# Position rows added to h by GpSimd in SBUF instead of by TensorE in PSUM

## The diff under test

GpSimd adds the position rows to both tiles of a pair in SBUF, behind ScalarE's copies and ahead of the step's other GpSimd work; `y_product` loses its product with the identity. What reads h afterwards waits for the new semaphore. Two in place of three scatters stand ahead of `scale`.

```diff
@@ scale (GpSimd)
                     pool.wait_ge(s_norm, p + 3)
+                    pool.wait_ge(s_placed_rows, q + 1)
@@ GpSimd
+            def add_position_rows(p):
+
+                pool.wait_ge(s_h2, 2 * p + 2)
+                nc.gpsimd.tensor_tensor(h[:, 2 * p:2 * p + 2, :], h[:, 2 * p:2 * p + 2, :],
+                                        pos_bias[:, 2 * p // B:2 * p // B + 1, :].to_broadcast([P, 2, DX]), ALU.add)\
+                    .then_inc(s_placed_rows, 1)
+
             def sequence(p, a, half):
+                if live(p - 1):
+                    add_position_rows(p - 1)
                 if live(p - 3):
                     weigh(p - 3, 1 - a)
-                    scatter(p - 3, 1 - a, last=3, changed=p + 2 if live(p + 2) else None)
+                    scatter(p - 3, 1 - a, last=2, changed=p + 2 if live(p + 2) else None)
                 elif live(p + 2):
                     change_of(p + 2, a)
                 if p == 1:
                     make_padding()
                 scale(p, a)
                 if live(p - 3):
-                    scatter(p - 3, 1 - a, first=3)
+                    scatter(p - 3, 1 - a, first=2)
...
             scatter(q, q % 2)
+            early.until(2)
+            add_position_rows(SEQS - 1)
             early.until(3)
@@ normalize_second (ScalarE)
                 act.wait_ge(s_shift, p + 1)
+                act.wait_ge(s_placed_rows, p + 1)
@@ second_stats (VectorE)
-                dve.wait_ge(s_h2, 2 * p + 2)
+                dve.wait_ge(s_placed_rows, p + 1)
@@ y_product (TensorE)
-                nc.tensor.matmul(ps_oy[:, 0:DX], idn, pos_bias[:, t // B, :], start=True, stop=False)
-                nc.tensor.matmul(ps_oy[:, 0:DX], one_hot[:, t // 2 % HOTS, at:at + P], table[:, :], start=False, stop=False)
+                nc.tensor.matmul(ps_oy[:, 0:DX], one_hot[:, t // 2 % HOTS, at:at + P], table[:, :], start=True, stop=False)
```

More of the change, by code:

```diff
@@ L439, in lm_tower_kernel @@
         s_mom2 = sem("moments2_ready")
+        s_placed_rows = sem("position_rows_added")
         s_xhat2 = sem("xhat2_ready")
```

## The computation

```python
h = concat([pos_table[positions], nest_table[nesting], seg_table[segments]], -1) @ W
a = layernorm(h)
q, k, v = split(a @ w_qkv.T)                 # 8 heads of 64, chunks of 128 tokens
qp, kp = exp(q*s @ proj.T - max), exp(k @ proj.T - max)
o = (qp @ (kp.T @ v)) / (qp @ kp.sum + 1e-4)
h = h + o @ w_out.T + b_out                  # this h is what the change touches
gates = softmax(layernorm(h) @ Wg + bg)      # 8 experts, the best two
h = h + sum_over_top2(weight * expert_ffn(layernorm(h)))
```

## Baseline

| what | before |
| --- | --- |
| time, median of 3 runs | 348.35 us (347.7 to 348.86) |
| time of the profiled execution | 347.81 us |
| its span | 346.0 us |
| TensorE busy | 323.1 us (93%) |
| VectorE busy | 293.0 us (85%) |
| ScalarE busy | 243.4 us (70%) |
| GpSimd busy | 210.7 us (61%) |
| chain that ended last | TensorE 62%, GpSimd 17%, issue 8% |

### Profiler output for the unedited kernel

The page is one execution under the profiler, slowest core; times in us unless marked ns, Lnnn a source line. Parts: engine busy times, 40 slices in busy tenths (PEclk is TensorE's granted clock), DMA queues, the critical chain, the costliest instruction groups (busy, mean ns, idle before and its releaser), DMA issues.

```text
span 346.0 us, 11107 instructions
## 1 busy us (share of the span) xinstructions
PE 323.1 (93%) x3011; PEld 288.3 (83%) x3011; DVE 293.0 (85%) x1140; ACT 243.4 (70%) x744; POOL 210.7 (61%) x376
## 2 busy tenths in 40 slices
PE   7975999999999999999997999999989999999982
PEld 2652788888878888888786998999989999999972
DVE  6757799999988999999996688889888777778986
ACT  1633678888986888899885767777666767677630
POOL 8012152678886888888787567778877545545520
PEclk9995899999999999999999999999999999999998
DMA  6056637000101000110112341334553222227758
GB/s 171 15 168 189 184 90 184 10 29 35 36 30 36 28 29 28 36 37 28 37 36 64 63 84 52 90 85 90 109 118 100 75 81 65 83 70 221 248 164 250
DMA packets 33279, 30.68 MB, mean 89 GB/s; under 512 B 4845, under 2 KB 27464, under 8 KB 33224
## 3 DMA queue, kind: packets, MB, share of 16 engines
q1 hardware_dynamic: 25848, 18.90, 21.9%
q0 software_dynamic: 4224, 9.25, 7.8%
q10 hardware_dynamic: 3152, 1.89, 1.9%
HBM read 16.50 MB, written 13.52 MB: 87 GB/s over the span
## 4 chain that ended last, share of the span: by engine, by line
PE 62%; POOL 17%; issue 8%; DMA 5%; DVE 3%; ACT 2%; SPq 1%; POOLq 0%; DVEq 0%; ACTq 0%
PE ps_v L1838 9%; PE ps_oy L1838 8%; PE ps_out L1828 7%; POOL slots_dram L757 7%; PE ps_q L1828 6%; PE ps_out L1743 5%; PE ps_oy L1761 4%; PE ps_qT L1731 3%; POOL rstd L713 3%; DMA y_dram<-heads_out,place 2%; PE ps_qT L1722 2%; PE ps_oy L1752 2%; PE ps_ln L1820 2%; PE ps_k L1828 2%; POOL rows L736 2%
## 5 line engine op out<-in xcount | busy, mean ns | idle before, releaser
L784 POOL DMA_INDIRECT y_dram<-heads_out,place x68 | 69.1, 1016 | 42.6 <-ACT heads_out L931 32.3
L757 POOL DMA_INDIRECT slots_dram<-rows,row_id x64 | 65.1, 1016 | 20.9 <-issue 20.6
L922 ACT ACTIVATE k_prime<-ps_q,b_T 128x128 f32<-128x128 f32 x108 | 31.7, 365 | 17.1 <-PE ps_q L1828 16.9
L922 ACT ACTIVATE k_prime<-ps_out,b_T 128x128 f32<-128x128 f32 x105 | 30.8, 365 | 16.7 <-PE ps_out L1828 16.0
L1838 PE MATMUL ps_v<-w_tile,k_prime 128*128 128x128 f32 x288 | 38.6, 277 | 3.6 <-issue 1.9
L1838 PEld LDWEIGHTS ps_v<-w_tile,k_prime 128*128 128x128 f32 x288 | 35.0, 192 | 4.8 <-issue 3.5
L1838 PE MATMUL ps_oy<-w_tile,k_prime 128*128 128x128 f32 x280 | 37.3, 276 | 0.7 <-issue 0.7
L1743 PE MATMUL ps_out<-context,qT 128*128 128x130 f32 x256 | 37.3, 289 | 0.4 <-ACT context L879 0.4
L1828 PE MATMUL ps_out<-sT,w_tile 128*128 128x128 f32 x280 | 37.0, 276 | 0.0
L1761 PE MATMUL ps_oy<-out_w,oT 128*128 128x136 f32 x256 | 36.5, 286 | 0.0
L1354 DVE COPY w_tile<-w_all 128x640 f32 x71 | 35.1, 495 | 0.2 <-issue 0.2
(11 more groups left out here) (297 smaller groups left out, 859.6 us busy)
## 6 DMA issues: line engine op xcount, KB each, us to landing
qkv_rows<-slots_dram SPq DMA_DIRECT2D x71, 73.0 KB
y_sum<-y_dram SPq DMA_DIRECT2D x14, 256.0 KB, 3.7
w_all<-in_L_ffn_W SPq DMA_DIRECT2D x1, 2048.0 KB, 13.8
w_all<-in_L_ffn_W SPq DMA_DIRECT2D x8, 256.0 KB, 4.5
out<-h SPq DMA_DIRECT2D x6, 256.0 KB, 3.6
y_dram<-heads_out,place POOLq DMA_INDIRECT x68
y_dram<-y_sum SPq DMA_DIRECT2D x2, 512.0 KB, 6.7
slots_dram<-rows,row_id POOLq DMA_INDIRECT x64, 2.7
```

The source lines that it names most:

```text
L757: nc.gpsimd.indirect_dma_start(slots_dram[:, :], bass.IndirectOffsetOnAxis(row_id[:, place_of(p, a), j, k:k + 1], 0), rows[:, place_of(p, ...
L784: nc.gpsimd.indirect_dma_start(y_dram[:, :], bass.IndirectOffsetOnAxis(place[:, a, :], 0), y[:, a, :], None).then_inc(s_placed[a], 16)
L922: last = nc.scalar.activation(hT[:, a % 2, c, :], ps_up[a % 2][0][:, c * P:c * P + P], ACT.Relu, bias=b1_T[:, bass.ds(experts[0] * FC + c, ...
```

## On the chip

The edit cost 8.8% of the run time.

The changed kernel takes 379.38 us (median of 4 runs, 378.02 to 380.28) against 348.61 us for the kernel before in the same rounds: 1.088 times as long, 95% interval 1.0842 to 1.0919, so 30.8 us slower. The span of the profiled execution is 378.5 us.

The account below looks back on a forecast made before the run. GpSimd and TensorE were taken to pace each other, with no room for a longer order. Eleven pairs at 1.75 us cost 19 us, the last pairs perhaps 1.5 us, partly hidden: 367.5 us, 8 times in 10 between 358 and 374.

Parts of the forecast that it names:

- TensorE would stand 2.3 us per pair and a pair would take about 11.4 in place of 9.63 us: Pairs 3 to 13: TensorE's embedding product comes at about 149.5 instead of 147.12, behind GpSimd's addition, weighing and subtraction.
- A pair costs its standing and no more, "with no waste elsewhere": Steady pairs: the 2.3 us stand less 0.48 us is the whole cost, giving about 11.4 us a pair.
- The 0.48 us of TensorE per pair come back: TensorE, every pair: two products with the identity go, each freeing 0.24 us before the next product.
- the strongest way to the other side: Addition fits GpSimd's issue gaps, TensorE alone sets the pace: 32 x 0.24 us off, 341 us; faster by over 0.3%: 4%.
- The moved scatter changes nothing in the loop: GpSimd's scatter moved behind the scales: it only lets GpSimd reach the addition as h is ready, shortening nothing.
- The pairs before the eleven break even, the last lose perhaps 1.5 us: Outside pairs 3 to 13: earlier pairs, without weighing, roughly even; last ones lose some 0.7 us each, perhaps 1.5 in all.

## Looking back

### Why the prediction named the way rightly and the size too small

The main cause is the place of the addition in GpSimd's order. It waits for ScalarE's copy of h, which comes out of TensorE in the same step, and it stands ahead of the weighing and the subtraction that TensorE's embedding product waits for. TensorE executes in order, so it stands still for 1.9 us in every steady pair. With the addition moved behind the subtraction and nothing else changed, the kernel took 356.2 us in place of 379.4 us: 23 of the 31 us lost are gone.

The loss divides as follows, by the profiled executions, which lie 32.5 us apart: 14.4 us are longer pairs at the full clock, in the ten intervals from pair 3 to pair 13; 8.1 us are the low clock in the same intervals; 6.1 us lie ahead of them and 4.0 us behind.

- *TensorE would stand 2.3 us per pair and a pair would take about 11.4 in place of 9.63 us.* Right in mechanism, a little high in size. TensorE stood 1.90 us and a pair at the full clock took 11.11 us. The addition took 0.76 us where 0.7 was estimated. With the addition left out and its wait kept, a pair took 10.49 us, so 0.85 of the 1.48 us that a pair lost come by waiting alone. (2.3 less 0.48 is 1.82; the forecast went on with 1.75, which is a slip of under 1 us over eleven pairs.)
- *A pair costs its standing and no more, "with no waste elsewhere".* This step failed. After a stall TensorE may fall to the lower level of its clock (1.2 in place of 2.4 GHz), and then eight output products take 1.91 in place of 0.98 us on the chain of waits. It happened in five of the ten intervals from pair 3 to pair 13, 1.6 us each time, so that such a pair took 12.71 us. With products of zeros put into TensorE's stall and the order left as it is, the low clock was gone from these intervals and the time was 369.7 in place of 379.4 us. So 8 to 10 of the 31 us are the clock, and without them the time lies within the range that was given. The profile before had the granted clock at 1.00 in the steady pair and TensorE busy throughout; the forecast took TensorE's steady work away and kept the clock.
- *The 0.48 us of TensorE per pair come back.* They are no gain of their own in the steady pairs: with the product left out and nothing added, the pair stayed at 9.64 us and the kernel took 345.0 us in place of 349.4. So the strongest way to the other side, 341 us by TensorE's pace, was not there to be had even with an addition that costs nothing.
- *The moved scatter changes nothing in the loop.* Right: with three scatters ahead of the scales again and nothing else changed, the kernel took 378.1 us in place of 379.4 us.
- *The pairs before the eleven break even, the last lose perhaps 1.5 us.* This step failed too, and by nearly as much as the clock: the two ends cost 6.1 and 4.0 us. Of the 6.1 us, 1.5 us are the step into pair 3, one of the eleven forecast. The additions of the two pairs before it have no weighing behind them but wait for h all the same, and these pairs lost 1.4 and 0.7 us. The other 2.5 us lie ahead of any addition: the last scales before the first addition start at 45.30 us in place of 42.84, and TensorE was at the low clock until about 43 us in place of 37. In the kernel with the wait but no addition and in the one with products of zeros in the stall, whose order is the same up to there, these scales start at 43.80 and 43.88 us, so some 1.5 of the 2.5 us are not the change's doing. Of the 4.0 us behind, 3.0 us lie ahead of the last copy of h; there the granted clock was 0.86 in two stretches of 12 us, where the kernel before and the one with the products of zeros had 1.00. Which instructions hold the rest was not taken apart.

### What to carry to other kernels

When work moves to an engine that looks idle, follow what its next instructions release: an instruction that waits for the pipeline's newest result should stand behind those that feed the pipeline's next step. Here the same addition of 0.76 us cost 31 us ahead of the subtraction and 7 us behind it. Price the place by the time from the awaited result to the engine that stands, here from h's copy to the embedding product, and not by the busy time of the operation. And a stall that comes back in every pair on TensorE is priced twice, by its length and by what the clock may do after it; filling it with products that nobody reads tells the two apart, if they start no sum in a bank that is in use.

### What the runs showed of the hardware

Stalls of TensorE that are short against the pair brought the clock down, though not in every pair: 1.90 us of standing in pairs of 11.11 us was followed by the low level in five of the ten intervals from pair 3 to pair 13, with about 1.6 us more time in each. With these stalls filled but for 0.36 us, and the order as it was, the granted clock was 1.00 over the whole stage. It was 1.00 over the stage too with 1.13 us of standing in pairs of 10.35 us, and with 1.28 us in pairs of 10.49 us.

The first rise of the clock came at different times in the profiled executions, though TensorE's order up to there was the same: between 36 and 38 us with products of zeros that started sums, between 38 and 40 us with products of zeros that added, and also with the wait but no addition, and between 42 and 44 us in the changed kernel.

Extra products that started sums in unused columns of a PSUM bank went with a wrong output; the same products, adding to those columns, left the output right.

An operation of VectorE can be held by one of GpSimd. The comparison that VectorE makes for the experts (128x32 f32, operands in SBUF) takes 0.17 to 0.19 us in the kernel before and in the changed one. With the addition behind the subtraction it took 0.88 to 1.09 us in nine of the ten pairs from 4 to 13: it started while GpSimd's subtraction or addition ran and ended as the addition did (131.57 to 132.65 us, the addition 131.84 to 132.60 us). With the addition left out and its wait kept it took 0.50 us in most pairs and ended as the subtraction did. In the pair whose chain is shown, GpSimd's own order holds the chain, so this cost nothing there.
